# Attention and a routed feed-forward in one program: the order of the work at both ends of a batch

### Which function is being tuned?

```python
x = x + xattn(_layernorm(x), ctx, seg, ...)
x = x + ffn(_layernorm(x), ...)

def xattn(q, kv, seg_id, ...):          # 8 batches, 512 rows, 512 keys, 16 heads of 128
    kv_c, q_c = kv @ W_kvc, q @ W_dq                     # to 256 and to 384
    q_nope, q_rope = heads(q_c @ W_uq), rope(heads(q_c @ W_qr))
    k_nope, v, k_rope = heads(kv_c @ W_uk), heads(kv_c @ W_uv), rope(kv_c @ W_kr)
    scores = (q_nope . k_nope + q_rope . k_rope) * scale
    good = (k_ids <= seg_id) & (k_ids >= seg_id - 8)
    attn = softmax(where(good, scores, -1e30))
    return (attn @ v) @ W_o

def ffn(x, ...):
    xn = layernorm(x) * ln_gamma + ln_beta
    # sign(xn) @ signatures picks a cluster, then one of 64 tiles for each row;
    # the tile's 16 features are scaled by the least and greatest value that any row
    # of that tile has, and a table of 16 cells gives the spline's delta
    return x + scatter(delta)
```

### What does the change do?

Nine things move; no matmul and no element of work is added or dropped.

- Rows 0 and 1 of the next batch (`norm_stats`, `norm_x`) are normalised in the first quad of a middle batch and not in its last head; their loads and GpSimd's two powers move with them.
- The last seven operations of a feed-forward tile (`range_of_slice`) go to slot 1 of head 3.
- In the first quad the feed-forward's normalising steps are spread over heads 0 and 1.
- VectorE's adds of an output bank stand ahead of a slot's piece, and the add that began a head now ends the head before it.
- ScalarE's sign comes after the fourth exponential of head 1.
- In head 1 of the first quad the attended product comes after the fourth score tile.
- At the end of a middle batch the turning of the next rows is put between the last projections and behind the last attended product.
- The last output tile of a batch is projected after the ctx projection; its store follows later, and the stores have two semaphores.
- The statistics of rows 2 and 3 come after both adds of an output tile.

```diff
                     wait_apart(sp, fullB, b * BN + 3)
-                    wait_apart(sp, s_x1, 16 * TT * b)
+                    wait_apart(sp, s_x1_first, 16 * b)
                     sp.dma_start(fsel, o_t[b - 1, q]).then_inc(s_x1in, 16)
                 else:
-                    wait_apart(sp, s_f, ((b - 1) * TT + q) * NF)
+                    wait_apart(sp, s_f, ((b - 1) * TT + q) * NF - 7)
...
+            def store_x1(b, t):
+                in_c, in_d = pos_end(b, t)
+                wait_apart(sp, freeC, in_c + 1)
+                wait_apart(sp, freeD, in_d + 1)
+                sp.dma_start(o_t[b, t], acc[:, t, :]).then_inc(s_x1_first if t == 0 else s_x1, 16)
...
                 else:
+                    if not last:
+                        load_xs(b + 1, 0)
+                        load_xs(b + 1, 1)
                     heads(b, 0, 1, True)
...
+                    into(b + 1, 0, 1, lambda: store_x1(b, TT - 1))
+                    wait_apart(sp, s_x1_first, 16 * (b + 1))
+                    wait_apart(sp, s_x1, 16 * (TT - 1) * (b + 1))
...
+                def ffn(q, rows=False):
                     ffn_rstds(b - 1, q)
+                    if rows:
+                        rstds(b + 1, [0])
                     ffn_sums(b - 1, q, fsel)
                     ffn_select(b - 1, q)
+                    if rows:
+                        rstds(b + 1, [1])
 
...
-                    ffn(0)
+                    ffn(0, not last)
...
-                    rstds(b + 1)
+                    rstds(b + 1, range(0 if first else 2, TT))
...
-                    if not head0:
+                    late = q0 and i == 1
+                    if not head0 and not late:
                         attended(b, *before)
-                    turned(b, q, i, 0)
-                    if i == 1 and not first:
-                        sign(b - 1, q)
+                    if not late:
+                        turned(b, q, i, 0)
...
+                    if late:
+                        turned(b, q, i, 0)
                     turned(b, q, i, 1)
                     expo(b, q, i, 3)
+                    if i == 1 and not first:
+                        sign(b - 1, q)
+                    if late:
+                        attended(b, *before)
...
                     stage_turned(b + 1, 0, False)
+                    if first:
+                        stage_turned(b + 1, 1, False)
+                attended(b, NQ - 1, HQ - 1)
+                if not last and not first:
                     stage_turned(b + 1, 1, False)
-                attended(b, NQ - 1, HQ - 1)
...
+                    assert c.n == NF - 7
+
+                def range_of_slice():
+
+                    xk = xsl[:, k, :]
+                    c.n = NF - 7
...
+                later = [[range_of_slice] if slot == 1 else [] for slot in range(4)]
+                if isinstance(t, int) and t == 0 and not tail:
+                    return [[[stats_x, aggregate_x], [], [norm], []], [[stats_norm, aggregate_norm], [scale_in], [shift_in], []],
+                            [[score_tiles], [choose], [], [take_slice]], later]
                 return [[[stats_x, aggregate_x], [norm], [stats_norm, aggregate_norm], []],
                         [[], [scale_in], [shift_in], []],
-                        [[score_tiles], [choose], [], [take_slice]]]
+                        [[score_tiles], [choose], [], [take_slice]], later]
...
-            def prologue(b):
+            def prologue(b, last_add=None):
                 rope_q(b, 0)
                 kvc_lo(b, 0, psB, freeB)
                 kvc_lo(b, 1, psA, freeA)
+                if last_add is not None:
+                    last_add()
                 rope_k(b)
                 q_lo(b, 0, 0)
                 k_lo(b, 0, 0)
...
-                        for part in (ffn[i % len(ffn)][slot] if ffn else ()):
+                        for part in (ffn[i][slot] if ffn else ()):
...
-                    def add_before():
-                        if i == 0 and not q0:
-                            add_out(b, q - 1, 0, 4)
-                        if i == 1 and not q0:
+                    def add_last():
+                        if i == HQ - 1:
+                            add_out(b, q, 0, 4)
+                        elif i == 0 and not q0:
                             add_out(b, q - 1, 1, 0)
-                        if i == 2 and not q0:
+                        elif i == 1 and not q0:
                             add_out(b, q - 1, 1, 4)
-                        if i == HQ - 1:
+                        elif i == 2:
                             add_out(b, q, 0, 0, first_quad)
 
...
                     first_quad = isinstance(q, int) and q == 0
-                    add_before()
                     if nxt is not None:
                         rope_q(b, nxt)
                     mask_scores(b, q, i, 0, head0, vf)
                     invert(b, q, i, 0)
                     if i == 1:
                         values_lo(b, q, 2)
+                    add(0)
                     piece(0)
 
-                    add(0)
                     mask_scores(b, q, i, 1, head0, vf)
                     if not head0:
                         turned_lo(b, *before, 3)
                     invert(b, q, i, 1)
                     if i == 1:
                         values_lo(b, q, 3)
+                    add(1)
                     piece(1)
 
-                    add(1)
                     mask_scores(b, q, i, 2, head0, vf)
                     invert(b, q, i, 2)
                     piece(2)
-                    if not head0:
+                    late = q0 and i == 1
+                    if not head0 and not late:
                         attended_lo(b, *before)
-                    turned_lo(b, q, i, 0)
+                    if not late:
+                        turned_lo(b, q, i, 0)
                     if head0:
                         values_lo(b, 0, 0)
 
                     elif nxt is not None:
                         q_lo(b, nxt, 0)
                         k_lo(b, nxt, 0)
+                    if late:
+                        turned_lo(b, q, i, 0)
                     turned_lo(b, q, i, 1)
                     invert(b, q, i, 3)
+                    if late:
+                        attended_lo(b, *before)
                     if i == 0 and not q0:
                         values_lo(b, q, 0)
+                    add_last()
                     piece(3)
                     if i == 0:
                         values_lo(b, q, 1)
...
+                if not first and not last:
+                    rows = [[lambda: norm_stats(b + 1, 0), lambda: norm_x(b + 1, 0)],
+                            [lambda: norm_stats(b + 1, 1), lambda: norm_x(b + 1, 1)]]
+                    for step, part in zip((6, 7, 10, 11), rows[0] + rows[1]):
+                        ffn[step // TT][step % TT].append(part)
...
-                    head(q - 1, HQ - 1, False, q)
+                    head(q - 1, HQ - 1, False, q, steps(q - 1))
...
-                def rows(t):
-                    return [lambda: norm_stats(b + 1, t), lambda: norm_x(b + 1, t)]
-
-                early = not first and not last
-                head(NQ - 1, HQ - 1, False, None,
-                     [[rows(0)[0:1], rows(0)[1:2] + rows(1)[0:1], rows(1)[1:2], []]] if early else None)
-                add_out(b, NQ - 1, 0, 4)
+                head(NQ - 1, HQ - 1, False, None, steps(NQ - 1))
...
-                    add_end(b, t, 0)
+                    if last or t < TT - 1:
+                        add_end(b, t, 0)
+                        add_end(b, t, 1)
                     if t < 2 and not last:
                         norm_stats(b + 1, t + 2)
-                    add_end(b, t, 1)
-                    if t < 2 and not last:
                         norm_x(b + 1, t + 2)
...
-                    prologue(b + 1)
+                    prologue(b + 1, lambda: (add_end(b, TT - 1, 0), add_end(b, TT - 1, 1)))
...
                     scores(b, q, i, 2, vf)
-                    if not head0:
+                    late = q0 and i == 1
+                    if head0:
+                        values(b, 0, 0)
+                    elif not late:
                         attend(b, *before)
-                    else:
-                        values(b, 0, 0)
-                    turn_probs(b, q, i, 0)
+                    if not late:
+                        turn_probs(b, q, i, 0)
                     out(2)
 
                     scores(b, q, i, 3, vf)
+                    if late:
+                        attend(b, *before)
+                        turn_probs(b, q, i, 0)
                     turn_probs(b, q, i, 1)
                     if i == 0 and not q0:
                         values(b, q, 0)
...
                 turn_probs(b, NQ - 1, HQ - 1, 2)
                 out_proj(b, NQ - 1, 0, 5)
                 turn_probs(b, NQ - 1, HQ - 1, 3)
-                out_proj(b, NQ - 1, 0, 6)
-                out_proj(b, NQ - 1, 0, 7)
```

(57 more changed lines are left out.)

### What did one profiled run look like?

How to read it: one execution, slowest core, us unless ns; L and a number is a source line. 1 busy time by engine, 2 the same in 40 slices (tenths; PEclk the granted TensorE clock), 3 DMA queues, 4 the chain that set the end, 5 groups by cost and what they waited for, 6 DMA issues and landing times.

```text
span 3487.1 us, 49460 instructions
## 1 busy us (share of the span) xinstructions
PE 3160.9 (91%) x13890; PEld 2414.2 (69%) x13890; DVE 2098.2 (60%) x4426; ACT 1483.5 (43%) x2879; POOL 723.8 (21%) x522
## 2 busy tenths in 40 slices
PE   7999799998899998999899988999989999999636
PEld 4788657776677757777577766777567775777522
DVE  2555437674567636666366754776467763676656
ACT  2655425542444525444254534544244442544300
POOL 5222231113111131110311122111311103111126
PEclk9999999999999999999999999999999999999855
DMA  5554444444443444443444434344444434444201
GB/s 199 181 177 163 171 150 144 131 130 131 159 138 130 133 145 161 133 132 134 142 136 135 138 135 158 124 138 138 143 149 134 135 116 170 143 130 130 89 26 3
DMA packets 172395, 475.49 MB, mean 136 GB/s; under 512 B 34384, under 2 KB 65360, under 8 KB 151648
## 3 DMA queue, kind: packets, MB, share of 16 engines
q1 hardware_dynamic: 167184, 472.86, 41.0%
q0 software_dynamic: 5072, 0.88, 0.5%
HBM read 369.57 MB, written 70.52 MB: 126 GB/s over the span
## 4 chain that ended last, share of the span: by engine, by line
PE 71%; DVE 13%; issue 6%; ACT 4%; POOL 3%; DVEq 1%; DMA 1%; SPq 0%; ACTq 0%; POOLq 0%
PE psC L1660 15%; PE psD L1653 10%; PE psA L1593 7%; PE psB L1602 5%; PE psT L1644 5%; PE psD L1612 4%; PE psA L1562 4%; PE psS L1629 3%; PE psS L1635 3%; PE psS L1631 3%; PE psS L1630 3%; PE psS L1632 3%; PE psB L1562 3%; DVE x_slice L1289 2%; POOL out_dram L832 1%
## 5 line engine op out<-in xcount | busy, mean ns | idle before, releaser
L1660 PE MATMUL psC<-w_o_pair,attn_hi 128*128 128x512 f32 x1920 | 640.2, 415 | 92.1 <-DVE acc L1211 42.8
L937 ACT ACTIVATE exps_ring<-exps_ring,neg_max 128x512 f32<-128x512 f32 x512 | 370.4, 723 | 506.5 <-DVE neg_max L1183 506.4
L1183 DVE CUSTOM_DVE_ANT_0 exps_ring<-psS,mask 128x512 f32<-128x512 f32 x512 | 353.5, 690 | 337.3 <-PE psS L1635 319.2
L948 ACT ACTIVATE probsT_hi<-psT 128x512 fp32r<-128x512 f32 x512 | 305.9, 597 | 420.6 <-PE psT L1644 420.5
L1660 PEld LDWEIGHTS psC<-w_o_pair,attn_hi 128*128 128x128 f32 x1920 | 333.6, 191 | 162.2 <-DVE acc L1211 57.8
L943 ACT ACTIVATE exps_ring<-exps_ring,row_sum_inverse 128x512 f32<-128x512 f32 x512 | 369.0, 721 | 74.7 <-DVE row_sum_inverse L1189 74.4
L1195 DVE TENSOR_TENSOR probsT_lo<-psT,probsT_hi 128x512 fp32r<-128x512 f32 x512 | 351.2, 686 | 61.7 <-ACT probsT_hi L948 61.7
L1660 PE MATMUL psC<-w_o_pair,attn_lo 128*128 128x512 f32 x960 | 382.4, 398 | 0.0
L1211 DVE TENSOR_TENSOR acc<-acc,psC 128x512 f32<-128x512 f32 x448 | 306.0, 683 | 56.1 <-PE psC L1660 25.2
L1644 PE MATMUL psT<-ident,exps_ring 128*128 128x128 f32 x2048 | 310.9, 275 | 1.6 <-ACT exps_ring L943 1.6
L1644 PEld LDWEIGHTS psT<-ident,exps_ring 128*128 128x128 f32 x2048 | 257.8, 141 | 69.9 <-ACT exps_ring L943 2.0
(11 more groups left out here) (224 smaller groups left out, 5550.2 us busy)
## 6 DMA issues: line engine op xcount, KB each, us to landing
w_o_pair<-w_o_split SPq DMA_DIRECT2D x112, 1024.0 KB, 5.2
w_uq_ring<-w_uq_split SPq DMA_DIRECT2D x112, 384.0 KB, 3.3
w_uk_ring<-w_uk_split SPq DMA_DIRECT2D x112, 256.0 KB, 2.7
w_uv_quad<-w_uv_split SPq DMA_DIRECT2D x28, 1024.0 KB, 5.1
w_qr_sorted<-w_qr_split SPq DMA_DIRECT2D x28, 768.0 KB, 4.3
x_stage<-in_x_dram SPq DMA_DIRECT2D x32, 512.0 KB, 5.6
x_stage<-in_ctx_dram SPq DMA_DIRECT2D x32, 512.0 KB, 3.4
acc<-in_x_dram SPq DMA_DIRECT2D x32, 512.0 KB, 5.5
```

What stands on the lines that cost most here:

```text
L937: act.activation(E[:, qt, :], E[:, qt, :], ACT.Exp, scale=-1.0, bias=mx[:, i % 2, qt:qt + 1], accum_out=rs[:, i % 2, qt:qt + 1]).then_inc( ...
L1183: dve.tensor_tensor_reduce(E[:, qt, :], psS[qt % 2][:, :], mask[:, qt, :], -SCALE, BIG, ALU.add, ALU.min, mx[:, i % 2, qt:qt + 1]).then_in ...
L1660: mm_ = pe.matmul(ps[:, :], attn[a][:, 2 * pair + i, t * P:(t + 1) * P], WO[:, half, o, i, :], start=i + a + o == 0, stop=i + a == 2)
```

### How long did it take before?

| | |
|---|---|
| time, median of 3 | 3492.74 us (3491.07 to 3497.81) |
| profiled execution, its own time | 3488.8 us |
| its span | 3487.1 us |
| PE busy | 3160.9 us (91%) |
| DVE busy | 2098.2 us (60%) |
| ACT busy | 1483.5 us (43%) |
| POOL busy | 723.8 us (21%) |
| chain that ended last, by engine | PE 71%, DVE 13%, issue 6%, ACT 4%, POOL 3% |

### What did the forecast say?

TensorE was taken as the bound, its waits lying around batch ends. Savings of 67 (11.1 us at six boundaries), 5 and 1 us, less 24, gave 49, about 46 rounded down: 3447 us, between 3422 and 3474.

### Faster or slower?

Faster: a run takes 2.2% less time than it did.

The changed kernel took 3416.44 us (median of 4, 3415.34 to 3417.62) against 3493.05 us (median of 4, 3491.07 to 3497.81) for the kernel before: a ratio of 0.978, 95% interval 0.9768 to 0.9792, 76.6 us less. The forecast was 3447 us, so the direction was right and the size outside the range.

A forecast was written before the change was run, and what follows sets the result against it.

The forecast's parts named there:

- the clock: Stretch where the row statistics stood, granted clock 0.91: 20 us there cost at most 1.8 us, so nothing was counted.
- Adds in front: Middle boundary, projection bank: adding first and moving the feed-forward tile's last part gives back about 4 of 5.5 us.
- rows and sign: First quad: two tiles of rows and ScalarE's later sign may delay tile scores; 4 us a boundary taken off, 24 us.
- The values bank's wait in head 0: Middle boundary: the spread first tile, one normalisation less in the first head, gives 2.5 of 4.3 us.
- The narrowed queries' wait: Middle boundary: attending later in head 1 gives 2 of the 2.2 us wait.
- the wait for the attended half: Middle boundary, last attended half: staged-row transposes behind the last attend give 1 of 1.5 us.
- The last tile: Batch end: last output tile behind the ctx projection covers the 1.6 us wait for narrowed ctx, 12.6 us in eight.

### Why was the prediction right in direction and too small?

**The main cause.** Two independent parts of the change make nearly all of the 76.6 us. The first quad's part alone (the first tile's normalising steps spread over two heads, the attended product of head 1 behind its fourth score tile, the sign later) took 39.0 us off. Moving the tile's last seven operations from the end of head 2 into head 3 took 33.7 us off alone. They act in different heads; together they give 72.7 us by addition; the two alone together were not run. That the first quad's part keeps its worth beside the other is seen on top of the seven operations and the adds in front: there it cut the first quad by 6.2 us a batch, against 4.8 us alone. What is left of the change is small in sum and large in its parts: adds in front of the pieces cost 10.4 us on top of the seven operations while the rows were still in the last head, moving those rows then gave 8.6 us (measured by putting them back), and the last output tile's new place gave 1.4 us, which the spread of the runs does not tell from nothing. The new order at the batch end was not run by itself; some 4 us of the 76.6 are left for it.

**The step that failed: only waits were priced.** The prediction summed TensorE's waits to a saving of 49 us, which it rounded to 46, and counted nothing for the clock. (One of the 49 us and the 3 us of rounding have no row behind them.) Idle time fell by 45.4 us, so as a sum of waits it was near, but by luck: it left out 17.8 us of waits for the rotary term that went, and 14.8 us of new waits at the turning of the next rows and 10.5 us ahead of first scores that came. The missing term is TensorE's busy time, 3160.9 to 3135.1 us with the same instructions. Most of it is the clock. In the kernel before, the last head of each middle batch waited about 3.65 us for a bank, and the matmuls behind the wait ran at the lower level, 1.2 GHz. These are the pieces of the chain of waits there, with six projection matmuls at 2.4 GHz, which follow other work without a break, and six behind the wait:

```profile
1204.04 1.40 PE psC L1660 x6
...
1213.15 0.70 DVE acc L1211
...
1213.89 2.83 PE psC L1660 x6
```

Six that start behind a short wait at 2.4 GHz take 1.67 us in this count. The window behind the long wait, with PEclk in the third column from the end:

```profile
1213.90:1217.50 3.60, 3.60 (x9) 2.83 (x10) 2.81 (x7) 1.54 (x3) 0.00 (x0) 0.53 0.21 80
```

What one such drop costs is read from head 2 of the first quad, which idled in neither of these two batches of the kernel before:

```profile
1347.70:1365.90 18.20, 18.17 (x87) 14.94 (x88) 13.50 (x34) 10.79 (x22) 2.07 (x2) 1.00 0.40 124
```

```profile
937.40:957.10 19.70, 19.70 (x87) 16.11 (x88) 13.45 (x34) 10.74 (x22) 2.02 (x2) 0.91 0.38 115
```

The same 87 matmuls took 18.17 us at 1.00 and 19.70 us at 0.91: 1.5 us. The prediction had seen the 0.91 of a window around one such drop and left it out as small, at most 1.8 us. Before, each of the six middle batches had such a drop in its last head and one to three more in its first quad; after, none lies in the last head. Summed over the clock records of the two traces, TensorE stood at the lower level for 276 us before and 242 us after, the tail included, and was busy in 161 and 121 us of them. At 1.5 us for 3.5 us (0.09 of 19.7 us, doubled) those 41 busy us are worth about 18 of the 25.8; this is an estimate. Most of it is the first quad's part: alone, with the six drops in the last heads still there, it took the drops of the first quads from twelve to three, the busy time at the lower level from 161 to 127 us and all busy time from 3160.9 to 3145.4 us. The Trainium skill, TensorE: Matmul & The Clock Gate, section Terms, puts the penalty at the throttled time times one less K/N (the granted share of the clock), which is half of it at the lower level, 17 us for the 34 here by estimate; the two windows agree nearly, with 0.43. The other 8 us or so are not settled. Part of them may be overlap: in a stream the first projection matmul starts 0.24 us before the transposes ahead of it end (1203.80 and 1204.04 us), behind a wait it cannot, and the changed kernel has 24 fewer idle stretches of over 0.1 us (201 and 177), about 6 us by estimate.

**The wait that it left out: the rotary term.** The waits of TensorE for it fell from 26.0 to 8.2 us, and the prediction did not name it. VectorE ran its operations in the order written, and the seven stood between the slice and the rotary part at the start of head 3. So it was in the kernel before (an add of 0.7 us stands between as well):

```profile
1038.88 1.89 DVE L1289 TENSOR_REDUCE x_slice<-xT 128x1024 f32 x1
...
1043.85 0.69 DVE L1144 TENSOR_TENSOR rope_term<-psA,cosT 128x512 f32<-128x512 f32 x1
```

With the seven operations moved and nothing else, each fourth head of the first three quads took 1.64 us less in the middle batches, 29.5 us, and the last batch 4.5 us less in its three; that is the whole 33.7 us. The prediction had looked for this gain in the last head's bank wait, and the last head kept its time in that run (17.37 and 17.55 us).

**Adds in front: right sum, wrong owner.** The prediction gave this step about 4 of 5.5 us at a boundary together with the seven operations. The bank waits there did fall, from 5.5 to 2.3 us. But the adds alone made the kernel 13 us slower (ratio 1.0045, 1.0028 to 1.0063): the waits for the bank fell by 3.9 us over the span and those for the rotary term rose by 14.1, for a reason that was not found. Together with the seven operations they shortened the last head by 2.9 us, and the end behind it grew by 4.1 us, where TensorE waited 3.3 us for the next bank, behind the row work. With the rows gone too, the last head (13.57 us) and the end (28.54 us) both came down. Whether the adds are worth having in the finished kernel was not tried.

**The rows: the cost was foreseen, the gain was not.** The prediction took 4 us a boundary off for rows and sign in the first quad. With the rows put back at the batch end the first quad is 5.0 us shorter, so 5.0 is their price. What they paid at the end, 6.4 us a batch, stood in no term of its own, and the kernel with the rows put back took 8.6 us more.

**The first quad's gains, partly spent on the rows.** The values bank's wait in head 0 fell from 4.0 to 0.9 us (2.5 of 4.3 was forecast). About 1 us of that is not the spread tile's: with the first quad's part alone the wait is 2.1 us, and in the full change with the last output tile put back it is 2.1 us too. With that tile late, the first score ahead of it waits longer instead. The narrowed queries' wait, 2.2 us, fell to 0.5 us in the kernel with the first quad's part alone, as forecast; in the full change it is 2.4 us, since the rows stand in heads 1 and 2 now. That step missed in the full kernel for this reason: with the rows put back at the end these waits are 3.5 us over the span and not 14.4.

**The end's order.** Turning the second of the next rows behind the last attended product cut the wait for the attended half from 1.5 to 0.6 us, about the 1 us forecast, but a wait of 1.3 us for another attended half came up in the first quad and is gone when the rows are put back. The new order brought a bill too: the turning of rows 2 and 3 now waits 1.6 and 0.8 us for their normalisation, 14.8 us more over the span (29.4 to 44.2). That their statistics, which now stand behind both adds of an output tile, are the cause is the likely reading; they were not moved back alone. The end is still 1.6 us shorter per batch (30.12 to 28.54).

**The last tile: the saving came with a bill.** The forecast was 1.6 us a boundary. The 12.6 us of waits for narrowed ctx did go (to 1.5). In exchange the first score of five middle batches waited 3.2 to 3.8 us where it had waited 1.6 to 1.9. With the tile, its adds and its store put back, the wait of the first score returned to at most 2.0 us and the time stayed (3417.88 and 3416.44 us). It lost 11.8 us of waits ahead of first scores and got 11.1 us for narrowed ctx, 3.2 us for the values bank and 3.1 us for the keys' high half.

That wait of the first score is most likely one for code, as a pattern in the traces says; no run varied it. The loop over batches jumps back just ahead of it, and in the DMA records of the changed kernel, of the one with the tile put back, of the one with the rows put back and of the kernel before, a packet of 16 KB on the instruction queue q8 starts 2.96 to 3.49 us ahead of each of these 20 first scores; at the two ends of the loop, where no such packet comes, the first score waits 0.7 to 1.1 us. What differs is where the packet starts: 0.4 us behind the last matmul with the tile late, 1.5 us ahead of its end with the tile early (1287.17 and 1287.47 us, first scores at 1290.26 and 1290.87). Just ahead of the wait the DMA share is 1.00 with the tile late and 0.07 with it early, but the time from the packet to the score is not longer at the high share (3.09 and 3.39 us). Why the packet starts later, for the load on the queues or for TensorE's place in its program, is open. Behind these waits of 3.2 to 3.8 us lie five of the changed kernel's six remaining drops of the clock in the middle batches; the sixth is behind a wait of 2.4 us for the narrowed queries. With the tile early there are eight drops, behind waits of 1.9 to 2.4 us, and the time at the lower level is the same (242 and 243 us), since two of the six last twice as long.

### What carries over to other kernels?

On an engine that runs its work in program order, as VectorE did here, ask of each piece not only which bank it delays, but which operation stands behind it and who waits for that; here seven small operations of about 1.5 us held back the rotary part of the next head, and moving them was worth 34 us, while handing a bank back sooner with those operations still in place cost 13. Price a wait of TensorE with what follows it: a wait of 3.65 us was followed by 1.2 GHz and cost about 1.5 us more than its length. Time two parts alone as well as together, since the adds were a loss by themselves and on top of the seven moved operations. The row move paid 8.6 us beside the adds in front; without them it was not tried.

### What did the runs show of the hardware?

- In the middle batches of the kernel before, all nine waits of TensorE of 3.6 to 4.3 us were followed by matmuls at half clock: the granted clock was 0.53 in the 3.6 us behind a wait of 3.64 us. Of ten waits of 1.8 to 2.3 us seven were followed by a drop and three were not.
- Behind the jump of the loop over batches TensorE's first matmul started 2.96 to 3.49 us after a 16 KB packet on the instruction queue had started, in 20 cases out of 20; the engine stood idle for 1.5 to 3.8 us of it.
- A wait of 0.34 us did not slow the matmuls behind it: the instruction behind six of 128x512 started 1.49 us after the first of them, and 1.48 us after it in a stream, at a granted clock of 1.00. What it costs beside its length is the 0.24 us by which the first matmul overlaps the transposes ahead of it in a stream.
